# Routing of a mixture of experts: picks from the logits, bf16 pieces in the placing matmul, products on GpSimd, expert weights loaded earlier

## The edit

The expert is picked from the logits (largest logit, lowest index) instead of from the probabilities. `best` becomes the reciprocal of the sum of exp(logit - largest), which is the largest probability; GpSimd splits it into three bf16 parts. The name of a row is split into `name_high` (block) and `name_low` (lane + 1). One-hot matrices and products are bf16, and the placing matmul has 5 x 32 columns, added up afterwards. Two of the five products are made by VectorE, three by GpSimd. VectorE waits for the exponential between the pick and the reading of the counts. `Wd` and `bd` are loaded by SyncE in turn `NIT + 2`, behind the row store of that turn, instead of after the last turn. A small exponential on a column of zeros stands ahead of the real one on ScalarE. `placed` is raised for the fetches once `row_of` is there. The core of the diff (the new buffers and their allocation are left out):

```diff
...
@@ -1269,6 +1279,12 @@
                 row_ready.up(2)
             if sweep and not last_sweep(i):
                 s.indices(sp, i + 1, halves=1 if isinstance(i, int) and i == NIT - 2 else 2)
+            if isinstance(i, int) and i == NIT + 2:
+                sp.wait_ge(tanhed, NB)
+                for e in range(NE1):
+                    sp.dma_start(m.Wd[:, e, :, :], io["Wd"][e].rearrange("(c p) d -> p c d", p=P)).then_inc(m.wd_in, 16)
+                sp.dma_start(m.bd, io["bd"].rearrange("(o e) d -> o e d", o=1).broadcast_to([P, NE1, D])
+                             ).then_inc(m.wd_in, 16)
         turns(sp, turn, 4, tail=2)
 
     def gpsimd(g):
@@ -1579,10 +1595,10 @@
     def sem(name):
         return ctx.enter_context(nc.semaphore("rt_" + name))
 
-    v_step, a_step, p_step, counted, laned = (
-        sem(s) for s in ("v_step", "a_step", "p_step", "counted", "laned"))
+    v_step, a_step, p_step, picked, weighed, counted, laned = (
+        sem(s) for s in ("v_step", "a_step", "p_step", "picked", "weighed", "counted", "laned"))
     placed = m.placed
-    CHUNK = 5
+    CHUNK, PLACED = 5, 5
 
     def per_block(c, e=NE1):
         return c.rearrange("p (b o) -> p b o", o=1).broadcast_to([P, NB, e])
@@ -1590,10 +1606,7 @@
     def per_expert(r, n):
         return r.rearrange("p (o e) -> p o e", o=1).broadcast_to([P, n, NE1])
     def sync(sp):
-        for e in range(NE1):
-            sp.dma_start(m.Wd[:, e, :, :], io["Wd"][e].rearrange("(c p) d -> p c d", p=P)).then_inc(m.wd_in, 16)
-        sp.dma_start(m.bd, io["bd"].rearrange("(o e) d -> o e d", o=1).broadcast_to([P, NE1, D])
-                     ).then_inc(m.wd_in, 16)
+        pass
 
     def vector(v):
         count = [0]
@@ -1604,22 +1617,19 @@
             v.wait_ge(v_step, count[0])
 
         link(v.tensor_reduce(m.col1, m.logit1, AX.X, ALU.max))
-        link(v.tensor_tensor(m.tmp1, m.logit1, per_block(m.col1), ALU.subtract))
-        v.wait_ge(a_step, 1)
-        link(v.tensor_reduce(m.col1, m.prob1, AX.X, ALU.add))
-        link(v.reciprocal(m.col1, m.col1))
-        link(v.tensor_tensor(m.prob1, m.prob1, per_block(m.col1), ALU.mult))
-        link(v.tensor_reduce(m.best, m.prob1, AX.X, ALU.max))
-
-        link(v.tensor_tensor(m.tmp1, m.prob1, per_block(m.best), ALU.is_lt))
+        link(v.tensor_tensor(m.tmp1, m.logit1, per_block(m.col1), ALU.is_lt))
         link(v.scalar_tensor_tensor(out=m.tmp1, in0=m.tmp1, scalar=float(4 * NE1),
                                     in1=per_expert(m.iota[:, 0:NE1], NB), op0=ALU.mult, op1=ALU.add))
-        link(v.tensor_reduce(m.col1, m.tmp1, AX.X, ALU.min))
-        link(v.tensor_tensor(m.pick, per_expert(m.iota[:, 0:NE1], NB), per_block(m.col1), ALU.is_equal))
-        v.wait_ge(p_step, 8)
+        link(v.tensor_reduce(m.tilef, m.tmp1, AX.X, ALU.min))
+        link(v.tensor_tensor(m.pick, per_expert(m.iota[:, 0:NE1], NB), per_block(m.tilef), ALU.is_equal))
+        v.wait_ge(p_step, 9)
         last = m.pick[:, NB - 1, :]
-        link(v.tensor_tensor(last, last, m.padmask, ALU.mult))
+        v.tensor_tensor(last, last, m.padmask, ALU.mult).then_inc(picked, 1)
+        v.tensor_tensor(m.prob1, m.logit1, per_block(m.col1), ALU.subtract).then_inc(picked, 1)
         link(v.tensor_scalar(m.steps, m.iota[:, 0:NB], float(P), None, ALU.mult))
+        v.wait_ge(a_step, 2)
+        link(v.tensor_reduce(m.col1, m.prob1, AX.X, ALU.add))
+        v.reciprocal(m.best, m.col1).then_inc(weighed, 1)
         v.wait_ge(counted, 1)
         link(v.tensor_copy(m.tot, m.ps[:, 1, 0:NB * NE1].rearrange("p (b e) -> p e b", e=NE1)))
         link(v.tensor_tensor_scan(out=m.cum.rearrange("p e b -> p (e b)"), data0=m.again.rearrange("p e b -> p (e b)"),
@@ -1637,6 +1647,7 @@
         link(v.tensor_tensor(m.before, m.ps[:, 0, 0:NB * NE1].rearrange("p (b e) -> p b e", e=NE1),
                              m.cum.rearrange("p e b -> p b e"), ALU.add))
         link(v.tensor_tensor(m.before, m.before, per_expert(m.starts, NB), ALU.add))
+        v.wait_ge(picked, 1)
         link(v.tensor_tensor(m.before, m.before, m.pick, ALU.mult))
         link(v.tensor_reduce(m.posf, m.before, AX.X, ALU.add))
 
@@ -1646,11 +1657,12 @@
         link(v.tensor_copy(m.lanef, m.lane))
         link(v.tensor_copy(m.tilef, m.slot))
         tiles = m.iota[:, 0:TILES].rearrange("p (o t) -> p o t", o=1).broadcast_to([P, NB, TILES])
-        link(v.tensor_tensor(m.worth[:, :, 1, :], tiles, per_block(m.tilef, TILES), ALU.is_equal))
-        hot = m.worth[:, NB - 1, 1, :]
-        link(v.tensor_scalar(hot, hot, m.padmask[:, 0:1], None, ALU.mult))
-        link(v.tensor_tensor(m.worth[:, :, 0, :], m.worth[:, :, 1, :], per_block(m.name, TILES), ALU.mult))
-        link(v.tensor_tensor(m.worth[:, :, 1, :], m.worth[:, :, 1, :], per_block(m.best, TILES), ALU.mult))
+        link(v.tensor_tensor(m.in_tile, tiles, per_block(m.tilef, TILES), ALU.is_equal))
+        hot = m.in_tile[:, NB - 1, :]
+        v.tensor_scalar(hot, hot, m.padmask[:, 0:1], None, ALU.mult).then_inc(weighed, 1)
+        v.wait_ge(weighed, 2)
+        v.tensor_tensor(m.pieces[:, :, 0, :], m.in_tile, per_block(m.name_high, TILES), ALU.mult).then_inc(laned, 1)
+        v.tensor_tensor(m.pieces[:, :, 1, :], m.in_tile, per_block(m.name_low, TILES), ALU.mult).then_inc(laned, 1)
         for b in range(0, NB, CHUNK):
             lanes = m.iota[:, 0:P].rearrange("p (o t) -> p o t", o=1).broadcast_to([P, CHUNK, P])
             v.tensor_tensor(m.lanehot[:, b:b + CHUNK, :], lanes, m.lanef[:, b:b + CHUNK].rearrange(
@@ -1664,28 +1676,37 @@
         link(v.tensor_copy(m.ofT, m.ofTf))
 
         v.wait_ge(counted, 2)
-        names, weights = m.ps[:, 2, 0:TILES], m.ps[:, 2, TILES:2 * TILES]
-        link(v.tensor_scalar(m.row_of, names, -1.0, 0.0, ALU.add, ALU.max))
-        link(v.tensor_scalar(m.spare, names, 0.5, None, ALU.is_lt))
-        link(v.tensor_scalar(m.idf, names, -1.0, None, ALU.add))
-        link(v.tensor_copy(m.weight, weights))
+
+        def placed_part(k):
+            return m.ps[:, PLACED, k * TILES:(k + 1) * TILES]
+        link(v.tensor_scalar(m.idf, placed_part(0), float(P), None, ALU.mult))
+        link(v.tensor_tensor(m.idf, m.idf, placed_part(1), ALU.add))
+        v.tensor_scalar(m.row_of, m.idf, -1.0, 0.0, ALU.add, ALU.max).then_inc(placed, 1)
+        link(v.tensor_scalar(m.spare, m.idf, 0.5, None, ALU.is_lt))
+        link(v.tensor_scalar(m.idf, m.idf, -1.0, None, ALU.add))
         link(v.tensor_tensor(m.spare, m.spare, m.padrow, ALU.mult))
         link(v.tensor_tensor(m.idf, m.idf, m.spare, ALU.add))
         v.tensor_copy(m.out_of, m.idf).then_inc(placed, 1)
+        link(v.tensor_copy(m.weight, placed_part(2)))
+        for k in (3, 4):
+            link(v.tensor_tensor(m.weight, m.weight, placed_part(k), ALU.add))
 
     def scalar(act):
-        act.wait_ge(v_step, 2)
-        act.activation(m.prob1, m.tmp1, ACT.Exp).then_inc(a_step, 1)
+        act.activation(m.warm, m.zeros[:, :], ACT.Exp).then_inc(a_step, 1)
+        act.wait_ge(picked, 2)
+        act.activation(m.prob1, m.prob1, ACT.Exp).then_inc(a_step, 1)
 
     def tensor(pe):
-        pe.wait_ge(v_step, 11)
+        pe.wait_ge(picked, 1)
         pick = m.pick.rearrange("p b e -> p (b e)")
         pe.matmul(m.ps[:, 0, 0:NB * NE1], m.tri, pick, start=True, stop=True)
         pe.matmul(m.ps[:, 1, 0:NB * NE1], m.ones[:, :], pick, start=True, stop=True).then_inc(counted, 1)
         for b in range(NB):
+            if b == 0:
+                pe.wait_ge(p_step, 17)
             if b % CHUNK == 0:
-                pe.wait_ge(laned, b // CHUNK + 1)
-            mm = pe.matmul(m.ps[:, 2, 0:2 * TILES], m.lanehot[:, b, :], m.worth[:, b, :, :].rearrange("p a t -> p (a t)"),
+                pe.wait_ge(laned, b // CHUNK + 3)
+            mm = pe.matmul(m.ps[:, PLACED, 0:PIECES * TILES], m.lanehot[:, b, :], m.pieces[:, b, :, :].rearrange("p k t -> p (k t)"),
                            start=(b == 0), stop=(b == NB - 1))
         mm.then_inc(counted, 1)
 
@@ -1693,16 +1714,33 @@
         g.memset(m.tri, 1.0).then_inc(p_step, 1)
         g.memset(m.padmask, 1.0).then_inc(p_step, 1)
         g.memset(m.again, 1.0).then_inc(p_step, 1)
-        g.iota(m.name, pattern=[[P, NB]], base=1, channel_multiplier=1,
+        g.iota(m.name_high, pattern=[[1, NB]], base=0, channel_multiplier=0,
+               allow_small_or_imprecise_dtypes=True).then_inc(p_step, 1)
+        g.iota(m.name_low, pattern=[[0, NB]], base=1, channel_multiplier=1,
                allow_small_or_imprecise_dtypes=True).then_inc(p_step, 1)
         g.iota(m.padrow, pattern=[[P, TILES]], base=N + 1, channel_multiplier=1,
                allow_small_or_imprecise_dtypes=True).then_inc(p_step, 1)
-        g.wait_ge(p_step, 5)
+        g.wait_ge(p_step, 6)
         g.affine_select(out=m.tri, in_=m.tri, compare_op=ALU.is_gt, fill=0.0, base=0, pattern=[[1, P]],
                         channel_multiplier=-1).then_inc(p_step, 1)
```

(33 more changed lines are left out.)

## The computation

```python
H = jax.nn.gelu(xf @ W1 + b1, approximate=False)          # 3125 x 1024
probs = jax.nn.softmax((H @ Wg + bg) / TEMP, axis=-1)     # 8 experts
assign = jnp.argmax(probs, axis=-1)
for e in range(Wd.shape[0]):
    y = H @ Wd[e] + bd[e]
    out = out + jnp.where((assign == e)[:, None], probs[:, e:e + 1] * y, 0.0)
```

## The kernel as it stood

| what | before |
|---|---|
| median of 3 runs | 1378.19 us (1377.87 to 1383.08) |
| the profiled execution | 1383.79 us, span 1381.2 us |
| PE busy, share of the span | 1211.1 us, 88% |
| VectorE / ScalarE / GpSimd busy | 47% / 26% / 61% |
| row stores (L1266) issued in the drain | 1145.39, 1160.44, 1174.66, 1185.20, 1193.72 us |
| last copy to `hrow` (L1427) | starts at 1192.61 us, 1.09 us |
| last logits (L1500), first routing operation (L1606) | 1193.23 us, 1193.43 us |
| granted clock of TensorE, 1180 to 1190, 1200 to 1230, 1240 to 1300 us | 1.00, 0.50, 1.00 |
| moved by DMA, 1200 to 1210 us | 353 GB/s |
| first transposes of the experts (L1748) | 1228.09 us |

### One profiled run, no edit

One profiled execution on the slowest core, in us unless ns is written; L12 is line 12 of the kernel. 1 busy time (PEld: TensorE's weight loads), 2 busy tenths in 40 slices (PEclk: granted clock), 3 DMA queues, 4 the chain that ended last, 5 costly groups with the idle time before them and its releaser, 6 DMA issues.

```text
span 1381.2 us, 28276 instructions
## 1 busy us (share of the span) xinstructions
PE 1211.1 (88%) x8404; PEld 1060.6 (77%) x8404; DVE 644.4 (47%) x2591; ACT 359.7 (26%) x979; POOL 849.2 (61%) x884
## 2 busy tenths in 40 slices
PE   4377898898988999978899999999999998479996
PEld 4246677777777777757789999999999997468885
DVE  6334556555555556451245545545545544422221
ACT  8001223222222223350013322322322324212221
POOL 2677777777777775017777777777777750014442
PEclk9557999999999899985679999999999999869998
DMA  7422222222222221133334444444444431575552
GB/s 250 133 54 52 52 55 69 68 59 65 67 58 66 67 61 52 41 113 96 107 104 143 134 145 144 131 145 144 131 145 146 130 114 46 177 253 183 184 183 84
DMA packets 94029, 153.65 MB, mean 111 GB/s; under 512 B 33377, under 2 KB 64556, under 8 KB 93840
## 3 DMA queue, kind: packets, MB, share of 16 engines
q0 software_dynamic: 37504, 102.29, 25.5%
q1 hardware_dynamic: 56464, 50.61, 11.4%
HBM read 123.66 MB, written 28.77 MB: 110 GB/s over the span
## 4 chain that ended last, share of the span: by engine, by line
PE 55%; POOL 22%; issue 11%; DMA 4%; DVE 3%; ACT 1%; SPq 1%; DVEq 0%; POOLq 0%; ACTq 0%
POOL work L519 17%; PE ps L553 10%; PE ps L1762 8%; PE ps L1385 6%; POOL region L519 5%; PE ps L1361 3%; PE ps L1364 3%; PE ps L1328 3%; PE ps L852 3%; DMA work<-g_table,src_now 2%; PE ps L1748 2%; PE ps L926 2%; PE ps L546 2%; PE ps L1306 2%; PE ps L1397 2%
## 5 line engine op out<-in xcount | busy, mean ns | idle before, releaser
L519 POOL DMA_INDIRECT region<-h_table,src_now x392 | 392.2, 1000 | 194.0 <-issue 193.1
L519 POOL DMA_INDIRECT work<-g_table,src_now x392 | 382.9, 977 | 121.5 <-issue 119.7
L553 PE MATMUL ps<-region 128*128 128x48 f32 x1568 | 213.3, 288 | 16.5 <-DMA region<-h_table,src_now 10.5
L553 PEld LDWEIGHTS ps<-region 128*128 128x128 f32 x1568 | 203.9, 207 | 24.0 <-DMA region<-h_table,src_now 14.6
L546 PE MATMUL ps<-work 128*128 128x128 f32 x784 | 149.2, 318 | 82.4 <-DMA work<-g_table,src_now 55.6
L649 DVE TENSOR_TENSOR region<-region,ps 128x128 f32 x392 | 112.8, 288 | 196.2 <-PE ps L546 138.1
L546 PEld LDWEIGHTS ps<-work 128*128 128x128 f32 x784 | 112.6, 207 | 118.2 <-DMA work<-g_table,src_now 70.0
L1721 POOL DMA_INDIRECT hT<-rows,work x32 | 30.8, 962 | 161.2 <-DVE work L1674 94.4
L852 PE MATMUL ps<-work 128*128 128x256 f32 x400 | 117.8, 447 | 2.5 <-ACT work L990 2.5
L1762 PE MATMUL ps<-region,work 128*128 x512 | 116.4, 381 | 0.0
L1762 PEld LDWEIGHTS ps<-region,work 128*128 128x128 f32 x512 | 95.5, 191 | 11.8
(11 more groups left out here) (247 smaller groups left out, 1828.0 us busy)
## 6 DMA issues: line engine op xcount, KB each, us to landing
rows<-work SPq DMA_DIRECT2D x25, 512.0 KB
region<-in_Wd SPq DMA_DIRECT2D x8, 1024.0 KB, 11.8
work<-g_table,src_now POOLq DMA_INDIRECT x392, 2.5
region<-h_table,src_now POOLq DMA_INDIRECT x392, 2.8
work<-in_xT SPq DMA_DIRECT2D x5, 640.0 KB, 9.4
h_table<-work SPq DMA_DIRECT2D x25, 128.0 KB, 1.8
gh_table<-edges SPq DMA_DIRECT2D x25, 128.0 KB, 2.2
region<-gh_table SPq DMA_DIRECT2D x25, 128.0 KB
```

The source lines that it names most:

```text
L519: g.indirect_dma_start(self.ring[:, j, :], None, self.table, bass.IndirectOffsetOnAxis(ap=self.m.src_now[:, j:j + 1], axis=0)).then_inc(se ...
L553: pe.matmul(m.ps[:, k % 2, c * GWIN:(c + 1) * GWIN], self.ring[:, j, c * P:(c + 1) * P], m.hot1[:, j, :], start=(j % SG == 0), stop=(j % S ...
```

## Forecast, written ahead of the run

A thin chain from last logits to first fetch was taken to set the change: +10.2 - 6.4 - 1 + 1 = +3.8 us, with first fetches perhaps half a microsecond earlier, giving 1381.5 us, range 1371 to 1387 us.

## On the chip

The kernel needs nearly the same time, 0.42% more.

The changed kernel takes 1385.83 us (median of 20 runs, 1379.97 to 1391.87), the kernel before, timed with it, 1379.35 us (20 runs, 1375.66 to 1384.68). The ratio is 1.0042 with a 95% interval of 1.0029 to 1.0054: 4.0 to 7.4 us slower, 5.8 us in the middle.

What follows compares the result with a forecast made beforehand.

Steps and rivals of the forecast that it cites:

- VectorE's reading of the counts 10.2 us later: Before the placing matmuls: counts read at 1210.8 instead of 1200.65 us, as VectorE waits for the exponential behind block 23's store.
- Placing matmuls shorter by 6.4 us: Between counts and first fetch: 50 float32 passes (10.93 us) become 25 bf16 ones at 0.18 us, 4.5 us together.
- Fetches released after three vector operations instead of seven: Between the placing matmuls and the first row fetch: fetches start after fewer vector operations, 1 us less.
- Products on GpSimd: Ahead of the placing matmuls: making products on GpSimd may put the matmuls' start back by about 1 us.
- First fetches landing half a microsecond earlier on quiet queues: At the first row fetches: quieter queues land them perhaps half a microsecond earlier, beyond the +3.8 us sum.
- The sum of the forecast: Last logits to first fetch: +10.2 - 6.4 - 1 + 1 = +3.8 us.
- less than half a per cent: Whole kernel: time stays within 0.5% of the kernel before, chance 0.68.
- The way to the other side: Block 23's store not held up, counts read at 1197.4 us, kernel 9.6 us earlier; faster by over 0.5%: chance 0.15.

## Review

### Why the prediction was right, and which step missed

The main cause of the 5.8 us: the load of the expert weights was put ahead of a small store in the same queue. SyncE spends 22 us issuing it; the row store of block 23 comes behind it and lands 32 us after the load's start; ScalarE may not reuse the one buffer of hidden rows before that, waits 14.09 us, and the softmax's exponential stands behind that copy in its program. VectorE waits 13.25 us for the exponential before it looks at the counts. Moved alone into the kernel before, the load made it slower by 1.0% (0.70 to 1.31%); with a separate buffer for the last block, and all else as changed, the kernel became faster than before by 0.7% (0.48 to 0.93%), and the time from the last logits to the first fetch fell from 35.25 to 22.41 us. With the load alone put back behind the last turn, and all else as changed, the kernel took as long as before (1381.47 against 1380.81 us, ratio 0.9991 to 1.0020): the gain of the shorter routing is then lost to the experts' wait for the load.

Point by point, from the last logits on:

- VectorE's reading of the counts 10.2 us later, forecast from the length of the load, its queue and the copy behind it. Measured +9.18 us. From the start of the load to the copy 31.6 us were forecast and 32.3 us measured. The rest is the drain, which the forecast had left as it was: 16 matmuls of it took 3.27 us instead of 1.91, which brought the last logits nearer to the load's end.
- Placing matmuls shorter by 6.4 us, from an estimated 0.18 us each. Measured 7.2 us: 25 of them took 3.73 us, 0.15 us each, where 50 float32 passes had taken 10.93. They even left the path: the forecast had the fetches hang on their end, but VectorE finishes its own operations 0.3 us after them and had no wait left there, where it had waited 6.92 us before. By this trace, still faster matmuls would bring nothing.
- Fetches released after three vector operations instead of seven, 1 us less. Measured 0.66 us from the end of the matmuls; the missing 0.3 us are the time for which VectorE was still at the operations ahead.
- Products on GpSimd, 1 us more until the matmuls can begin. This step missed: it was 3.7 us. Five products are made where there were two, GpSimd takes 2.19 us for each of its three, and VectorE is slowed beside it: its second product takes 2.32 us instead of 0.98, and its five one-hot pieces 6.41 instead of 3.75 (two of them take 2.14 us, the other three 0.81). That is 1.33 us more for each of three instructions, 4.0 us in all, while the three products take VectorE 2.79 us when it makes them itself. With them on VectorE, counts to matmuls took 12.3 us, with them on GpSimd 13.7, before the change 9.9. So some 2.4 us are the price of three more products even when VectorE makes them, and 1.3 us more that of handing them to GpSimd. The Trainium skill has the ground for it: "GPSIMD Engine Reference", section "Specifications", says that GpSimd shares its SBUF interfaces with VectorE and contends with vector instructions that have two SBUF inputs, which all of the slowed ones are. The trace agrees: with GpSimd idle the same product takes 0.98 us. The first product, begun 0.1 us before GpSimd's first, was not slowed (0.99 us).
- First fetches landing half a microsecond earlier on quiet queues. Not seen for the first: 4.72 us from its issue to the transposes, 4.66 before. The second landed 0.3 us sooner, 5.75 us against 6.08 from its issue.

The sum of the forecast, +3.8 us before that half, stands against +5.05 us in the traces, and the forecast of 1381.5 us against 1385.83 measured. Of the 4.3 us between these two, 1.2 us lie in the kernel before, which was put at 1378.19 us and took 1379.35 us over more runs. The 1.25 us between the sums are 2.7 us that the products cost more and 0.3 us that the earlier release brought less, against 1.0 us that the counts came sooner and 0.8 us that the matmuls were shorter than forecast. That these partly cancel is luck; the mechanism, a store behind the load and three waits behind the store, is not. That the change makes less than half a per cent held for the middle, 0.42%; the interval reaches 0.54%. The trace understates the loss if anything: from the issue of block 22's store to the first transposes it is 53.4 us before and 60.2 us after, 6.7 us more, since a longer drain hides in the wait. From that store to the end of the execution it is 206.5 us before and 212.3 us after, 5.8 us more, as by time.

The way to the other side that was named, a store that is not held up and a kernel near 1369 us, did not happen. How queue order works was the open point there. The Trainium skill says in "DMA: Bandwidth & Descriptors", section "Queues, rings and completion order", that SyncE's DMAs run over one ring on each DMA engine, and that an engine takes descriptors in ring order. The trace agrees for this store: it was issued at 1192.11 us and landed at 1201.6 us, behind bd, which was issued at 1188.70 us and landed at 1200.0 us. No priority of a small write over a large read shows.

### What to carry to other kernels

Before a large load is moved earlier, list what the same queue still has to send after it, who waits for that, and what stands behind the waiting instruction in its engine's program: here 4 KB per partition for a second buffer turned 0.4% slower into 0.7% faster. A prelude such as a table load is only as early as the instruction in front of it, and a chain that needs a value late should not wait for it early: VectorE took the exponential before the counts, though it needed it only for the products. What a later wait, or the load one turn later behind the store of block 23, would bring was not run here. And work handed to a second engine has to be charged with what it slows on the first: here 2.8 us of products were taken off VectorE and 4.0 us put on it.

### What the runs showed of the hardware

- The issue of a 1 MB DMA costs SyncE 0.7 to 0.8 us for the first two and then about 2.9 us each, 22 us for nine. 1 MiB in 2.9 us is about the rate at which the data moved (349 GB/s), so the issue seems to be held to the pace of the transfers; no run here varied their size or number.
- bf16 did not make VectorE's products faster: 128x800 with bf16 inputs and output (the weight's parts, all products on VectorE) took 0.98 us, in float32 0.99 us. One input was a broadcast along the innermost axis. It made TensorE's matmuls shorter (10.93 to 3.73 us), not VectorE's products.
- In the drain the same 16 matmuls of turn 28 took 1.91 us in some executions and 3.2 to 3.5 us in others. They took 1.91 us in the kernel before and with all products on VectorE, where the granted clock of the 10 us stretch that holds them, or most of them, was 1.00. They took 3.27 us after the change (clock 0.83), 3.17 us with the load alone moved (0.83), 3.24 us with the load moved back (0.87) and 3.54 us with the separate buffer (0.84): the slowing comes with and without the load. 1.00 is the level of 2.4 GHz, and 0.83 to 0.87 a stretch partly at the level of 1.2 GHz. TensorE had waited 2.3 to 2.4 us for VectorE in front of them each time, so these traces do not tell what makes the difference.
